# Row maxima by tiles of 64 query rows with two heads above one another, logits in halves of 64 keys, new unit tables

### Which function is being tuned?

```python
qkv = x @ w_attn + b_attn                       # q, k, v: 16 heads of 8 channels
att = einsum('bhqd,bhkd->bhqk', q, k) * 8**-0.5
att = softmax(where(causal, att, -inf), axis=-1)
y = einsum('bhqk,bhkd->bhqd', att, v)
x = layernorm(x + y @ w_proj + b_proj)
x_prev = rows of x shifted down by one
r = sigmoid((mu_r*x + (1-mu_r)*x_prev) @ W_r)
k = (mu_k*x + (1-mu_k)*x_prev) @ W_k
x = layernorm(x + r * (square(relu(k)) @ W_v))
```

### Which lines change?

- **Maxima.** Query tiles have 64 rows instead of 128 (`TILES` = 8, tile t has (t+1)*64 keys). The matmuls of two heads write the upper and the lower 64 partitions of the same bank, and one DVE pass takes the maxima of both. A group then has 18 passes of 512, 448, 384, 320, 256, 192, 128 and 64 columns (nine on each side) in its ten units, in place of 16 of 512, 384, 256 and 128: 4608 columns in place of 5120. `m_max` and the target rows of `stack_rows` are laid out to match, `mask_wide` has a triangle of 64 in each half.
- **Logits.** Each product of 128 keys is two of 64 keys into the two halves of the bank, with the same columns. So both products use PE in 64 x 64 pieces. A group's products go from 16 to 36 (maxima) and from 16 to 32 (logits).
- **Weighted values.** `PV_UNITS` becomes (0, 6, 6, 6): three tiles stand together.
- **Preparation.** Both halves of `xT` are copied by ACT. The mid parts are made by POOL instead of ACT. SP issues seven of the first twelve stacking DMAs and ACT five. `b_v_wide` and `mu_rest` go from DVE to POOL, the sum of biases to unit 0 of the main loop. Group 0's four row DMAs are issued by SP and ACT, two each. PE gets products of zeros: 2 and then 20 of 512 columns before the first maxima, and four 64 x 64 pieces of 512 columns (`idle_quarters`) after each of the 18 units.
- **Tables.** All tables are new. On PE `kT` goes from unit 32 to 30, `r` from 35 to 33, `k` from 8 to 7, `v` from 11 to 14, `proj` from 13 to 11; on DVE `add1` from 13 to 11, `stats2` from 21 to 16; on SP the parts of k from 20 to 13 and 15.

```diff
-MX_FILLS = fills((3,), (2, 0), 1, 1)
+MX_FILLS = [(s, tiles) for tiles in ((7,), (6, 0), (5, 1), (4, 2), (3,)) for s in (1, 0)]
-PV_UNITS = (1, 5, 7, 7)
+PV_UNITS = (0, 6, 6, 6)
-SP_AT = {'q_high': 9, 'k_high': 9, 'q_mid': 10, 'q_low': 17, 'k_mid': 20, 'k_low': 20, 'store': 38, 'x_res': 1, 'x_in': 22}
+SP_AT = {'q_high': 5, 'k_high': 9, 'q_mid': 6, 'q_low': 9, 'k_mid': 13, 'k_low': 15, 'store': 39, 'x_res': 19, 'x_in': 15}
 # maxima
-                for h, t in MX_FILLS[u][1]:
-                    n, (side, slot) = (t + 1) * P, side_of(group % SLOTS, h)
-                    last = mm(ps[:, at:at + n], q_st[b % 2][side, slot, t * P:(t + 1) * P], k_st[b % 2][side, slot, 0:n],
-                              start=True, stop=True)
+                s, tiles = MX_FILLS[u]
+                for t in tiles:
+                    n, queries = (t + 1) * HALF_ROWS, slice(t * HALF_ROWS, (t + 1) * HALF_ROWS)
+                    for i in range(HG // SIDES):
+                        side, slot = side_of(group % SLOTS, s * (HG // SIDES) + i)
+                        last = mm(ps[i * HALF_ROWS:(i + 1) * HALF_ROWS, at:at + n], q_st[b % 2][side, slot, queries],
+                                  k_st[b % 2][side, slot, 0:n], start=True, stop=True)
 # logits
-                    last = mm(ps[:, at:at + n], k_st[b % 2][side, slot, t * P:(t + 1) * P], q_st[b % 2][side, slot, t * P:T],
-                              start=True, stop=True)
+                    for i in range(P // HALF_ROWS):
+                        keys = slice(t * P + i * HALF_ROWS, t * P + (i + 1) * HALF_ROWS)
+                        last = mm(ps[i * HALF_ROWS:(i + 1) * HALF_ROWS, at:at + n], k_st[b % 2][side, slot, keys],
+                                  q_st[b % 2][side, slot, t * P:T], start=True, stop=True)
+            def idle_quarters():
+                for side in range(SIDES):
+                    rows = slice(side * HALF_ROWS, (side + 1) * HALF_ROWS)
+                    for i in range(P // HALF_ROWS):
+                        mm(ex_ps[2 - side][i * HALF_ROWS:(i + 1) * HALF_ROWS, :], idle[rows, 0:HALF_ROWS], idle[rows, :],
+                           start=True, stop=True)
             values(-1)
+            turn_idle(20)
             pe.wait_ge(ones_stacked[0], 16)
             for unit in range(LEAD):
                 maxima(unit)
+                idle_quarters()
 # SP, first slots; ACT now has first_slots(act, 1, 0) and first_slots(act, 0, 1), and no mids
             first_slots(sp, 0, 0)
-            first_slots(sp, 1, 0)
             first_slots(sp, 0, 2)
+            first_slots(sp, 1, 1)
             first_slots(sp, 1, 2)
 # reduce_maxima
-                for h, t in MX_FILLS[u][1]:
-                    n = (t + 1) * P
+                s, tiles = MX_FILLS[u]
+                for t in tiles:
+                    n = (t + 1) * HALF_ROWS
 # POOL
+            for i in range(2):
+                _, part, _, rest = q_and_k[i]
+                pool.wait_ge(rest_done[i], 1)
+                pool.tensor_copy(part[:, 1, :], rest[:, :]).then_inc(mid[i], 1)
```

85 lines of the change are left out of this document (50 added, 35 removed).

### What did one profiled run look like?

One profiled execution on the slowest core, in us unless ns is written; L12 is line 12 of the kernel. 1 busy time (PEld: TensorE's weight loads), 2 busy tenths in 40 slices (PEclk: granted clock), 3 DMA queues, 4 the chain that ended last, 5 costly groups with the idle time before them and its releaser, 6 DMA issues.

```text
span 317.1 us, 7851 instructions
## 1 busy us (share of the span) xinstructions
PE 279.0 (88%) x2449; PEld 119.7 (38%) x2450; DVE 276.1 (87%) x1236; ACT 252.4 (80%) x504; POOL 223.5 (70%) x426
## 2 busy tenths in 40 slices
PE   7289878999999999999899989998999898897971
PEld 3113323344343534443345335433534334333341
DVE  5599789999999999999999999999999999961475
ACT  2323886799978999999999999999989897797550
POOL 5520573668776889688968898688868897587722
PEclk9755999999999999999999999999999999997997
DMA  2361341134112510252125212341035101110011
GB/s 87 98 156 34 77 127 38 34 89 119 37 36 51 135 35 26 73 136 69 35 69 138 69 36 67 80 130 37 1 104 132 41 3 35 36 35 1 2 33 34
DMA packets 32939, 20.43 MB, mean 64 GB/s; under 512 B 7297, under 2 KB 32898, under 8 KB 32898
## 3 DMA queue, kind: packets, MB, share of 16 engines
q1 hardware_dynamic: 31394, 19.08, 22.6%
q10 hardware_dynamic: 1504, 0.85, 1.1%
HBM read 4.72 MB, written 2.10 MB: 22 GB/s over the span
## 4 chain that ended last, share of the span: by engine, by line
PE 46%; DVE 32%; ACT 6%; issue 6%; POOL 5%; DMA 2%; SPq 2%; POOLq 0%; DVEq 0%; ACTq 0%
DVE masked L881 22%; PE pv_ps L541 14%; PE sh_ps L473 9%; PE ex_ps L525 9%; PE sh_ps L479 7%; PE mx_ps L510 4%; DVE stats L916 3%; ACT probs L704 2%; POOL probs L1124 2%; ACT vals L740 1%; PE sh_ps L466 1%; DVE y_rows L899 1%; SPq L342 1%; DVE m_max L881 1%; DMA b_row<-in_L_attn_b_attn_dram 1%
## 5 line engine op out<-in xcount | busy, mean ns | idle before, releaser
L881 DVE CUSTOM_DVE_ANT_0 masked<-mx_ps,mask_wide 128x384 f32<-128x384 f32 (+3 forms) x512 | 216.6, 483 | 12.9 <-PE mx_ps L510 12.6
L704 ACT ACTIVATE probs<-ex_ps 128x512 f32<-128x512 f32 x320 | 174.8, 608 | 20.8 <-PE ex_ps L525 18.2
L510 PE MATMUL mx_ps<-k_st,q_st 64*128 64x384 bf16 (+3 forms) x512 | 106.7, 311 | 13.6 <-DMA k_st<-k_part 6.0
L525 PE MATMUL ex_ps<-q_st,k_st 64*128 64x128 bf16 (+3 forms) x512 | 99.3, 302 | 6.4 <-DMA q_st<-m_turn 4.2
L1124 POOL TENSOR_SCALAR_AFFINE_SELECT probs<-probs 128x512 f32<-128x512 f32 x128 | 79.4, 638 | 21.0 <-ACT probs L704 20.9
L541 PE MATMUL pv_ps<-probs,vals 128*32 128x512 f32 (+3 forms) x1024 | 89.2, 444 | 2.4 <-DVE y_rows L899 1.6
L525 PEld LDWEIGHTS ex_ps<-q_st,k_st 64*128 64x128 bf16 x512 | 34.5, 94 | 84.6 <-ACT probs L704 55.9
L510 PEld LDWEIGHTS mx_ps<-k_st,q_st 64*128 64x128 bf16 x512 | 33.6, 94 | 37.9 <-DVE m_max L881 25.1
L881 DVE DVE_READ_ACCUMULATOR2_ANT m_max<- 128x1 f32 x512 | 43.5, 85 | 0.0
L541 PEld LDWEIGHTS pv_ps<-probs,vals 128*32 128x32 f32 x1024 | 22.4, 108 | 24.3 <-issue 18.1
L1200 POOL TENSOR_TENSOR mixT<-mix_cur,mix_prev 128x512 f32<-128x512 f32 x14 | 17.8, 1272 | 1.6 <-ACT mix_prev L760 1.6
(11 more groups left out here) (147 smaller groups left out, 337.3 us busy)
## 6 DMA issues: line engine op xcount, KB each, us to landing
q_st<-q_part SPq DMA_DIRECT2D x42, 128.0 KB
k_st<-k_part SPq DMA_DIRECT2D x42, 128.0 KB, 2.4
x_in<-in_L_attn_x_dram SPq DMA_DIRECT2D x8, 256.0 KB, 2.9
q_st<-m_turn SPq DMA_DIRECT2D x128, 2.0 KB
x_res<-in_L_attn_x_dram SPq DMA_DIRECT2D x8, 256.0 KB, 2.9
out_dram<-o_sb SPq DMA_DIRECT2D x7, 256.0 KB, 2.4
q_st<-q_part SPq DMA_DIRECT2D x4, 96.0 KB
k_st<-k_part SPq DMA_DIRECT2D x4, 96.0 KB, 3.0
```

What stands on the lines that cost most here:

```text
L510: last = mm(ps[:, at:at + n], q_st[b % 2][side, slot, t * P:(t + 1) * P], k_st[b % 2][side, slot, 0:n], start=True, stop=True)
L525: last = mm(ps[:, at:at + n], k_st[b % 2][side, slot, t * P:(t + 1) * P], q_st[b % 2][side, slot, t * P:T], start=True, stop=True)
L704: act.activation(dst, src, ACT.Exp, scale=SCALE).then_inc(exp_done, 1)
L881: last = dve.tensor_tensor_reduce(out=masked[unit % len(masked)][:, at:at + n], in0=mx_ps[unit % MX_BANKS][:, at:at + n], in1=mask_wide[:, ...
```

### How fast was the old version?

| | |
|---|---|
| timed runs | 316.94, 317.06, 317.44 us; median 317.06 |
| the profiled execution | 318.81 us, its span 317.1 us |
| busy in the span | PE 279.0 us (88%), DVE 276.1 (87%), ACT 252.4 (80%), POOL 223.5 (70%) |
| L881, DVE passes for the maxima | 512 |
| L704, ACT exponentials | 320 |
| mean granted TensorE clock | 0.956 of full |

### What was expected?

The prediction took DVE to set the pace in most places and PE in one. Head 4.6, sequences 9.7 and end 0.75 us sum to 15.0, taken from 317.06: 302.0 us, range 295 to 312.

### Did it help?

Change in run time: -1.6%.

The changed kernel takes 313.24 us (median, 311.49 to 314.04); the kernel before, timed beside it, 317.25 (316.94 to 317.59). The ratio is 0.9841, with a 95% interval of 0.9807 to 0.9875: 4.0 us gained where 15 were forecast, and the time lies above the forecast's range. In these few runs it also scatters more, 0.8% against 0.2%; but the kernel before, in 23 later runs, ranged from 316.17 to 319.76. The profiled execution of the changed kernel took 313.52 us, its span 311.5.

A forecast was written before the change was run, and what follows sets the result against it.

The forecast's parts named there:

- What bounds the kernel: Six sequences: DVE, busy 193.87 of 203.52 us, sets the pace in most places and PE in one.
- DVE's passes: Groups of maxima: 512 columns fewer (0.53 us), two passes more (0.15 us); 0.38 us less a group, 12.1 over 32.
- PE's halves: Maxima and logits on PE: the halves run side by side and cost nothing beyond what the units cost now.
- A sequence: Six sequences, costed in four stretches of units: each falls from 33.92 to 32.3 us, 9.7 us together.
- a rectifier: Units 22 to 31: 0.5 us added to ACT's 7.11 for the rectifier that follows `kT`, giving 7.6 us.
- The head: Stretch before the six sequences: first maxima 0.4 us earlier, less DVE work, higher clock from zero products; 4.6 us gained.
- The end: Last two groups of maxima, where DVE is busy all of 16.20 us: 2 x 0.38 = 0.75 us gained.
- Slower: Rival, 9%: the two halves of a product run one after the other on PE; 24 us more, 341 us.
- Less: Rival, 23%: the halves' weight loads hold PE up behind short matmuls; a sequence takes 32.9 us, total 305.7 us.
- Head alone: Rival, 9%: ACT or POOL takes DVE's place in the sequences, whose length stays; 5.4 us gained, 311.7 us.
- The range: Whole kernel, 295 to 312 us: leaves out the slower case, no change and the far ends, some 17%.

### Why was the prediction wrong?

- **What bounds the kernel** was read too simply: "DVE sets the pace in most places and PE in one". In tens from unit 0 on, PE is busy throughout in two of four stretches and DVE in one. The cut into units 2 to 11 of the earlier trace rows blurred that: PE had 8.56 of 8.61 there, and I took DVE's 8.63 for the length and PE for "no more than 8.56"; it measured 8.84, with PE busy for all of it.
- **DVE's passes**: the price was right, the count wrong. With 16 passes the saving is 0.53 us a group, 17 us over 32 groups instead of 12.1. A larger saving gave a smaller gain, and with the right count the forecast would have been no nearer.
- **PE's halves** at nothing: right. They run side by side, and more so than I said: maxima and logits of a unit overlap too.
- **A sequence**, the step that failed: 33.92 to 32.3, 9.7 us over six, by the fullest engine of each stretch. The plain length is 32.87, 33.84 - 0.97. Missed are units 22 to 31 (7.6 forecast, 8.09) and 32 to 1 (7.7, 8.21); that 12 to 21 came out at 7.80 where 8.1 was forecast, which covers the miss of units 2 to 11, was luck. In the second I took `kT`'s 1.1 us off PE and off the length; the stretch gave 0.63, and PE is still busy for all of it. In the first I took ScalarE's busy time plus a rectifier for the length, and no engine is full. That makes 6 x 0.97 = 5.8, and 3.05 is what the stretch really gave, the rest lost in long sequences. I had seen that one sequence of before was longer and not asked why.
- **The head**, 4.6 forecast, 1.24 measured. Right: the clock is at 1.00 in the maxima ahead of the sequences, and the third group fell from 9.41 to 7.50 (7.9 forecast). Wrong: the first two groups stayed at 14.2 us though DVE was busy only 12.67; the fourth stayed at 8.13 (6.95 forecast); the next two grew to 15.71. TensorE's waits behind this (start, us, operation, idle before and its releaser):

```profile
22.14 0.40 PE L524 MATMUL mx_ps<-k_st,q_st 64*64 64x512 bf16 x2 [0.75 <-DMA k_st<-k_part]
...
29.14 0.63 PE L477 MATMUL sh_ps<-ident,x_in 128*128 128x128 f32 x4 [1.03 <-DVE b_out L920]
...
45.38 0.42 PE L524 MATMUL mx_ps<-k_st,q_st 64*64 64x512 bf16 x4 [0.68 <-issue]
```

  TensorE waits for another slot of k before it goes on with the second group; the sum of the biases, moved out of the maxima, now holds TensorE's shared bank; and the wait before the second sequence's maxima (0.99 us on DVE) is still there (0.83), after which the clock is at 0.50 from 47.5 to 50.9. I had costed the moved biases at nothing without asking who waits for them. How much of the miss each wait makes was not tested.
- **The end**, 0.75 forecast; from the first exponential of the last sequence to the end of the span 53.16 became 51.63, 1.5 us.
- **The rivals.** *Slower* is refuted by the starts of the pieces. *Less* named the right length (32.9), by all that the rows show for the wrong reason: loads of 64 x 64 do take 106 ns, against 94 for 64 x 128, but they overlap, and from 128.79 us on TensorE starts 16 pieces of logits and maxima within 0.42 us. No run took the loads away by themselves. The Trainium skill says (TensorEngine Tiling (Array Packing), Gotcha 2: Feature Incompatibilities) that column tiling and the fast weight load exclude each other; the trace agrees in that the loads of the column pieces are the longer ones. *Head alone* came nearest in total (311.7) and had the wrong place: the sequences gave more than the head.
- **The range** ended at 312, with the case in which the sequences give nothing and the head all of its 4.6. That head and sequences could both fall short had no case, and neither had a cost of more instructions on TensorE: half as many again, and with them more fetches.

### What carries over to other kernels?

Before a saving on one engine is multiplied by the number of groups, cut a period into stretches small enough that one engine is busy throughout in each, and count the saving at most where that engine is the one; what it gives elsewhere is room into which work of the other stretches can be moved, and here only the two changes together paid. A stretch that an engine fills need not give when that engine is relieved (VectorE in the third ten). Where several engines are within a tenth of the period, as here, a saving on one can give less than half (0.97 of 2.13 us, 0.41 with the tiles alone). And count instructions as well as columns: the data move later when a fetch falls among them (0.4 to 1.7 us here), and a transfer with less than that to spare can show it.

### What was not expected of the hardware?

- A fetch of 16 KB of TensorE's instructions that begins within about 1.5 us of the last issue of three transfers of 128 KB delays their end by 0.4 to 1.7 us (all 21 late ends have such a fetch; of the 119 on time none has one between 1.3 us before and 2.2 us behind the issue).
- A change of TensorE's tile shape between two products costs some 0.14 us, lost overlap included (10.9 us over 80 changes in a sequence); products of one shape in different quarters of the array start 0.01 us apart.
- 1.8 us less of ScalarE's busy time in a sequence of 32.87 us left it at 32.92, though ScalarE is busy 31.2 us of it.
